# Reordering the second and third iterations of a software-pipelined attention: context keys in a bank of their own

### Which function is being tuned?

```python
# 1. self attention on layernorm(x), one head of 256
q, k, v = x @ Wq + bq, x @ Wk + bk, x @ Wv + bv
dist_sq = q_sq[:, :, None] + k_sq[:, None, :] - 2.0 * qk
attn = softmax(exp(-dist_sq), axis=-1)
x = x + (attn @ v) @ Wo + bo
# 2. cross attention, 16 heads of 16, keys and values from ctx_1024
q = layernorm(x) @ Wq + bq;  k = ctx @ Wk + bk;  v = ctx @ Wv + bv
energy = where(mask == 0, neg, einsum('nqhd,nkhd->nhqk', q, k))
x = x + softmax(energy / sqrt(16)) @ v @ Wo + bo
# 3. the two best of 8 experts (256 -> 1024 -> 256) for each token
x = x + sum over the two of weight * (relu(xs @ W1[e] + b1[e]) @ W2[e] + b2[e])
```

### What does the change do?

The context of batch 0 is split already in the first iteration, and `ck` of batch 0 is the first product of the second iteration, in bank 7. In the second iteration the transposition `xcT` and the cross queries `cq` of batch 0 come before the values (`st_value`) of batch 1 and before the cross values of batch 0. The third iteration gets a function of its own. In it `xnT` of batch 2, `ck` of batch 1 and the radial output of batch 1 stand ahead of the first scores of batch 0, and the projections of batch 2 and `cq` of batch 1 stand between the score steps; `k` of batch 2 goes to bank 7, `q` of batch 2 stays in bank 1, and both read the transposed rows from the third buffer. Some waits follow the new banks.

```diff
@@ -733,6 +733,7 @@
     at(-1, st_query_norms)
     if name != "tensor":
         at(-2, st_transpose, "xnT")
+    at(-1, st_context)
     at(-1, st_rbf)
     at(-1, st_rbf_split)
     combine_values(core, name, eng, 2)
@@ -747,50 +748,119 @@
     if name != "gpsimd":
         setup_over_of(core, name, eng)
     if name == "tensor":
+        eng.wait_ge(core.E["const_vec"], 6)
+        at(0, st_project, "ck")
         at(0, st_rbf_out)
         at(-1, st_project, "k")
         at(-1, st_project, "q")
-        eng.wait_ge(core.E["const_vec"], 6)
-        at(0, st_project, "ck")
+        at(0, st_transpose, "xcT")
         at(-1, st_key_norms)
+        at(0, st_project, "cq")
         at(-1, st_value)
-        at(0, st_transpose, "xcT")
         eng.wait_ge(core.E["const_vec"], len(weight_pieces(core)))
         at(0, st_cross_value)
+    elif name == "scalar":
+        split_weights(core, name, eng, 6, 2, "weights_last", 16 * 2)
+        at(0, st_project, "ck")
+        at(-1, st_project, "k")
+        at(0, st_transpose, "xcT")
+        at(-1, st_project, "q")
         at(0, st_project, "cq")
-    elif name == "scalar":
-        at(0, st_context)
-        split_weights(core, name, eng, 6, 2, "weights_last", 16 * 2)
-        at(-1, st_project, "k")
-        at(-1, st_project, "q")
-        at(0, st_project, "ck")
         at(-1, st_query_norms)
         at(-1, st_value)
-        at(0, st_transpose, "xcT")
-        at(0, st_project, "cq")
     elif name == "vector":
-        at(0, st_context)
+        split_weights(core, name, eng, 6, 1, "weights_last", 16 * 2)
+        at(0, st_project, "ck")
+        split_weights(core, name, eng, 7, 1, "weights_last", 16 * 2)
         at(0, st_rbf_out)
         at(0, st_moments, 1)
+        at(-2, st_moments, 0)
+        at(0, st_normalise, 1)
         at(-1, st_project, "k")
-        at(0, st_normalise, 1)
+        at(0, st_transpose, "xcT")
+        at(-1, st_key_norms)
         at(-1, st_project, "q")
-        split_weights(core, name, eng, 6, 1, "weights_last", 16 * 2)
-        at(0, st_project, "ck")
-        at(-1, st_key_norms)
-        split_weights(core, name, eng, 7, 1, "weights_last", 16 * 2)
+        at(0, st_project, "cq")
         at(-1, st_value)
-        at(0, st_transpose, "xcT")
         at(0, st_cross_value)
-        at(0, st_project, "cq")
-        at(-2, st_moments, 0)
     elif name == "gpsimd":
         at(0, st_moments, 1)
+        at(-2, st_moments, 0)
         at(-1, st_project, "k")
         at(-1, st_project, "q")
         at(-1, st_query_norms)
         at(0, st_rbf_out)
         at(-1, st_normalise, 0)
+
+
+def third_iteration(core, name, eng, it):
+
+    at = stages(core, name, eng, it)
+    if name == "tensor":
+        at(0, st_rbf)
+        at(-1, st_transpose, "xnT")
+        at(0, st_project, "ck")
+        at(0, st_rbf_out)
+        eng.wait_ge(core.E["masks_turned"], 16 * 6)
+        quad(at, 0)
+        at(-1, st_project, "k")
+        quad(at, 1)
+        at(0, st_transpose, "xcT")
+        at(-1, st_project, "q")
+        quad(at, 2)
+        at(0, st_project, "cq")
+        quad(at, 3)
+        at(-1, st_key_norms)
+        quad(at, 4)
+        at(-1, st_value)
+        for i in range(5, 8):
+            quad(at, i)
+        at(0, st_cross_value)
+        at(1, st_maxima)
+    elif name == "scalar":
+        at(0, st_context)
+        at(0, st_rbf)
+        at(-1, st_transpose, "xnT")
+        at(0, st_project, "ck")
+        at(-1, st_project, "k")
+        at(0, st_transpose, "xcT")
+        at(-1, st_project, "q")
+        at(0, st_project, "cq")
+        at(-1, st_query_norms)
+        at(-1, st_value)
+        at(1, st_maxima)
+    elif name == "vector":
+        at(-1, st_normalise, 0)
+        at(0, st_context)
+        at(0, st_rbf_split)
+        at(-1, st_transpose, "xnT")
+        at(0, st_project, "ck")
+        at(0, st_rbf_out)
+        at(0, st_moments, 1)
+        at(1, st_scores, 0)
+        at(0, st_normalise, 1)
+        at(-1, st_project, "k")
+        at(1, st_scores, 1)
+        at(0, st_transpose, "xcT")
+        at(1, st_scores, 2)
+        at(-1, st_project, "q")
+        at(0, st_project, "cq")
+        at(1, st_scores, 3)
+        at(-1, st_key_norms)
+        at(1, st_scores, 4)
+        at(-1, st_value)
+        for i in range(5, 8):
+            at(1, st_scores, i)
+        at(1, st_maxima)
+        at(-2, st_moments, 0)
+        at(0, st_cross_value)
+    elif name == "gpsimd":
+        at(-1, st_normalise, 0)
+        at(0, st_moments, 1)
+        at(0, st_rbf_out)
+        at(-1, st_project, "k")
+        at(-1, st_project, "q")
+        at(-1, st_query_norms)
         at(-2, st_moments, 0)
 
 
@@ -825,9 +895,10 @@
     if it.v == 0:
         second_iteration(core, "tensor", eng, it)
         return
+    if it.v == 1:
+        third_iteration(core, "tensor", eng, it)
+        return
     at(0, st_rbf)
-    if it.v == 1:
-        eng.wait_ge(core.E["masks_turned"], 16 * 6)
     at(3, st_heads_transposed)
     quad(at, 0)
     at(0, st_rbf_out)
...
@@ -1235,12 +1315,14 @@
         "xnT": (core.xn, 1, 0), "hT": (core.heads, 2, 2),
         "xcT": (core.xn_cross, 2, 0),
     }[which]
-    if which == "xnT" and ahead(b):
+    if which == "xnT" and b.v in (1, 2):
         bank, res = 5, 2
     done, hi, lo = (core.e[x] for x in (f"p_{which}", f"{which}_hi", f"{which}_lo"))
     ps = core.psum[bank]
     if name == "tensor":
-        if which == "xnT" and not ahead(b):
+        if which == "xnT" and beside(b):
+            core.e["xnT_lo"].wait(eng, b.back(1))
+        elif which == "xnT" and not ahead(b):
             bank_free(eng, b, (core.e["x2"], 4, 0), (core.e["x1"], 1, 1))
         elif which == "hT" and b.v < NB - 1:
             bank_free(eng, b, (core.e["e1"], -3, 1), (core.e["gate"], 1, 0))
@@ -1254,7 +1336,9 @@
         done.at(mm)
     elif name == "scalar":
         done.wait(eng, b)
-        if which == "xnT" and not ahead(b):
+        if which == "xnT" and beside(b):
+            core.e["p_v"].wait(eng, b.back(1), 0)
+        elif which == "xnT" and not ahead(b):
             core.e["p_cq"].wait(eng, b.back(1), 0)
         elif which == "hT":
             core.e["p_y2"].wait(eng, b.back(1), 0)
@@ -1288,6 +1374,16 @@
 def ahead(b):
 
     return b.v == 1
+
+
+def beside(b):
+
+    return b.v == 2
+
+
+def early_context(b):
+
+    return b.v < 2
 
 
 def products(eng, out, pairs, start=False, stop=False):
@@ -1310,18 +1406,30 @@
     moved = which in ("q", "k") and ahead(b)
     if moved:
         bank, tr = {"q": 4, "k": 3}[which], 2
+    elif which in ("q", "k") and beside(b):
+        bank, tr = {"q": 1, "k": 7}[which], 2
+    elif which == "ck" and early_context(b):
+        bank = 7
     ps = core.psum[bank]
     if name == "tensor":
         if moved and which == "q":
             eng.wait_ge(core.E["output_bias"], 1)
         elif moved:
             eng.wait_ge(core.E["value_lo"], 1)
+        elif which == "q" and beside(b):
+            core.e["x1"].wait(eng, b.back(1), 1)
         elif which == "q":
             bank_free(eng, b, (core.e["xnT_lo"], 0, 0))
+        elif which == "k" and beside(b):
+            core.e["ck_split"].wait(eng, b.back(1))
         elif which == "k":
             bank_free(eng, b, (core.e["cq_split"], 1, 1))
+        elif which == "cq" and early_context(b):
+            core.e["x1"].wait(eng, b, 0)
         elif which == "cq":
             core.e["ck_split"].wait(eng, b)
+        elif which == "ck" and early_context(b):
+            core.e["ck_split"].wait(eng, b.back(1))
         elif which == "ck":
             core.e["x1"].wait(eng, b, 0)
         w_hi, w_lo = core.w[m, "W" + n]
@@ -1393,7 +1501,7 @@
 
 
 def st_value(core, name, eng, b, it):
-    ps, tr = core.psum[2 if b.v > 1 else 6], 2 if ahead(b) else 0
+    ps, tr = core.psum[2 if b.v > 1 else 6], 2 if b.v in (1, 2) else 0
     if name == "tensor":
         if ahead(b):
             core.e["v_split"].wait(eng, b.back(1))
@@ -1420,7 +1528,7 @@
 
 
 def st_key_norms(core, name, eng, b, it):
-    ps = core.psum[3 if ahead(b) else 0]
+    ps = core.psum[{1: 3, 2: 7}.get(b.v, 0)]
     if name == "tensor":
         core.e["k_split"].wait(eng, b, 1)
         core.e["k_norm"].wait(eng, b)
@@ -1574,7 +1682,7 @@
         core.e["ksq"].wait(eng, b.back(-1))
         core.e["q_split"].wait(eng, b.back(-1))
     elif b.v == 0 and i == 1:
-        core.e["xnT_lo"].wait(eng, b.back(-1))
+        core.e["xnT_lo"].wait(eng, b.back(-2))
         core.e["v_split"].wait(eng, b.back(-1))
     if b.v in (0, NB - 1):
         if i >= 2:
@@ -1615,7 +1723,10 @@
 def st_maxima(core, name, eng, b, it):
     ps = core.psum[0 if b.v < NB - 1 else 2]
     if name == "tensor":
-        bank_free(eng, b, (core.e["ksq"], -2, 0), (core.e["cq_split"], -1, 1), (core.e["hT_lo"], 2, 0))
+        if b.v == 0:
+            core.e["cq_split"].wait(eng, b.back(-1))
+        else:
```

(12 more changed lines are left out.)

### What does the profiler show before the change?

The page is one execution under the profiler, slowest core; times in us unless marked ns, Lnnn a source line. Parts: engine busy times, 40 slices in busy tenths (PEclk is TensorE's granted clock), DMA queues, the critical chain, the costliest instruction groups (busy, mean ns, idle before and its releaser), DMA issues.

```text
span 615.7 us, 16538 instructions
## 1 busy us (share of the span) xinstructions
PE 554.7 (90%) x5587; PEld 483.8 (79%) x5588; DVE 358.9 (58%) x841; ACT 329.3 (53%) x726; POOL 234.9 (38%) x301
## 2 busy tenths in 40 slices
PE   3865989999999999978976899999999999999991
PEld 3854767777777777644555899999999999999991
DVE  4665776868686877767567886573233233233231
ACT  4550357574656656514733944555655655655650
POOL 6352131323231412100525554426446555455432
PEclk9897999999999999986975999999999999999997
DMA  7666644453618070840456856657667767667741
GB/s 219 164 87 132 74 65 60 68 91 54 105 42 117 22 137 5 129 147 20 150 180 230 266 163 174 179 170 232 191 175 230 193 175 220 202 177 220 199 94 19
DMA packets 56172, 85.90 MB, mean 140 GB/s; under 512 B 6704, under 2 KB 44880, under 8 KB 56112
## 3 DMA queue, kind: packets, MB, share of 16 engines
q1 hardware_dynamic: 46848, 73.98, 46.9%
q0 software_dynamic: 7872, 10.33, 9.0%
q10 hardware_dynamic: 1392, 0.79, 0.5%
HBM read 62.44 MB, written 9.31 MB: 117 GB/s over the span
## 4 chain that ended last, share of the span: by engine, by line
PE 77%; DVE 8%; ACT 5%; DMA 3%; issue 3%; SPq 1%; POOL 1%; POOLq 0%; ACTq 0%; DVEq 0%
PE pair L2453 21%; PE bank L2493 17%; PE bank L1296 16%; PE bank L1702 4%; PE pair L1557 4%; PE pair L1667 4%; DVE row_max L1610 2%; PE pair L1598 2%; PE bank L2417 2%; PE bank L1252 1%; DMA exp_ring<-L_attn_Wo 1%; PE bank L1797 1%; DMA q_stack<-cq_lo 1%; ACT prob L1478 1%; ACT p_hi L1481 1%
## 5 line engine op out<-in xcount | busy, mean ns | idle before, releaser
L2453 PE MATMUL pair<-slots_t,w_now 128*128 128x128 f32 x1248 | 146.6, 276 | 0.0
L2453 PEld LDWEIGHTS pair<-slots_t,w_now 128*128 128x128 f32 x1248 | 143.4, 193 | 0.0
L2463 ACT ACTIVATE hid<-pair,b_tile 128x128 f32<-128x128 f32 x312 | 88.6, 367 | 53.7 <-PE pair L2453 53.7
L2473 DVE TENSOR_TENSOR hid_lo<-hid,hid_hi 128x1024 fp32r<-128x1024 f32 x39 | 47.8, 1227 | 104.4 <-ACT hid_hi L2470 104.4
L2406 POOL DMA_INDIRECT out<-y,scatter_now x39 | 63.0, 1614 | 111.1 <-DMA out<-y,scatter_now 70.4
L1610 DVE TENSOR_REDUCE row_max<-pair 128x4 f32<-128x1024 f32 x64 | 78.0, 1222 | 24.4 <-PE pair L1598 24.3
L2493 PE MATMUL bank<-experts_w,hid_hi 128*128 x624 | 82.5, 284 | 0.0
L1684 ACT ACTIVATE exp_ring<-pair 128x1024 f32<-128x1024 f32 x64 | 64.9, 1027 | 23.7 <-PE pair L1667 20.9
L2493 PEld LDWEIGHTS bank<-experts_w,hid_hi 128*128 128x128 f32 x624 | 75.7, 188 | 0.0
L2391 POOL DMA_INDIRECT slots_in<-xn_rows,gather_now x39 | 43.6, 1118 | 25.9 <-POOL gather_now L2388 15.5
L2470 ACT ACTIVATE hid_hi<-hid 128x512 fp32r<-128x512 f32 x78 | 49.3, 632 | 4.7
(11 more groups left out here) (318 smaller groups left out, 1046.3 us busy)
## 6 DMA issues: line engine op xcount, KB each, us to landing
w_now<-L_ffn_W SPq DMA_DIRECT2D x39, 1024.0 KB, 5.0
experts_w<-L_ffn_W SPq DMA_DIRECT2D x8, 1024.0 KB, 7.7
k_stack<-ck_hi SPq DMA_DIRECT2D x32, 128.0 KB, 4.3
q_stack<-cq_hi SPq DMA_DIRECT2D x32, 128.0 KB, 4.3
ctx_in<-ctx SPq DMA_DIRECT2D x8, 256.0 KB, 2.8
k_stack<-ck_lo SPq DMA_DIRECT2D x16, 128.0 KB, 5.3
q_stack<-cq_lo SPq DMA_DIRECT2D x16, 128.0 KB, 4.9
out<-x SPq DMA_DIRECT2D x7, 256.0 KB, 5.3
```

Source lines behind the costliest of these rows:

```text
L2453: mm = eng.matmul(banks[half][:, f * P:(f + 1) * P], core.w1_now[b.p][:, c, start:start + P], core.slots_t[b.p][:, c, :], start=c == 0, st ...
L2463: act = eng.activation(core.hid[:, g, :], banks[half][:, f * P:(f + 1) * P], ACT.Relu, bias=core.b1_tile[b.p][:, g:g + 1])
L2473: core.m["hid_lo"].at(eng.tensor_tensor(core.hid_lo[b.p][:, :, :], core.hid[:, :, :], core.hid_hi[b.p][:, :, :].bitcast(F32), ALU.subtract))
```

### What were the times without the change?

| what | value |
|---|---|
| median of 3 runs | 616.42 us (613.39 to 618.71) |
| the profiled execution: its time | 617.46 us |
| its span | 615.7 us |
| TensorE (PE) busy | 554.7 us, 90% |
| VectorE (DVE) busy | 358.9 us, 58% |
| ScalarE (ACT) busy | 329.3 us, 53% |
| GpSimd (POOL) busy | 234.9 us, 38% |
| chain that ended last, PE share | 77% |
| the same, DVE, ACT, DMA | 8%, 5%, 3% |
| mean granted clock of TensorE | 0.951 |

### What was expected?

The prediction took the filling pipeline to be bound by the transfer of batch 0's cross queries. Gains of 4 us before the first scores and 7 us in the third iteration made 11 us: 605.5 us, range 601.5 to 611.

### Did it help?

Run time went down by 1.1%.

The changed kernel took 610.28 us as the median of 10 runs (607.54 to 613.09), the kernel before 617.44 us in 10 runs beside it (613.39 to 619.07). The ratio is 0.9894 with a 95% interval of 0.9868 to 0.992, so some 6.5 us less. The profiled execution took 613.09 us with a span of 611.3 us. It lies at the upper end of its ten, so its span is only 4.4 us shorter than that of before.

The account below looks back on a forecast made before the run.

Parts of the forecast that it names:

- The bound: While the pipeline fills, a transfer binds: TensorE idles 7.78 us until the last cross queries of batch 0 land.
- The first term: Queries leave about 5 us sooner, so batch 0's first scores start at about 46 us in place of 50.15: 4 us gained.
- The second term: Third iteration, its idle stretch filled and VectorE's work about 3.5 us less, lasts about 22 us, not 29.4: 7 us gained.
- The sum: Earlier first scores, 4 us, and a shorter third iteration, 7 us: 11 us gained in all.
- The clause that all after it shifts whole: What follows the third iteration is bound by TensorE in the same order and should shift whole.
- The other side: DMA engines 0.95 busy from 40 to 50 us: earlier issues only queue, first scores open some 3 us later, 619 us.

### Why the prediction held in its outcome, and where its sizes were off

**The main cause.** The kernel became faster because TensorE's wait of 7.78 us for the cross queries is filled with work of the third iteration (a transposition, the keys of batch 1, the radial output). The radial output and these keys alone took 4.4 us behind the first scores in the kernel before, and the third iteration became 4.0 us shorter. With that iteration's order alone the kernel took 611.42 us against 617.89, a ratio of 0.9898; the whole change gives 0.9894. With the second iteration's order alone it took 614.10 us, a ratio of 0.9946. No run parts the filling from the rest of the third iteration's new order.

**The outcome.** The forecast was 605.5 us with a range up to 611, and 610.28 us is just inside it. The gain of 1.06% (0.8% to 1.3%) is only just over the 1% to which the forecast gave a chance of 0.78.

**The bound, named rightly.** The prediction said that the filling of the pipeline is bound by the transfer of the queries. After the change the first scores follow the radial output with no wait, this transfer is no longer in the chain that ended last, and the next iteration opens at 72.91 us in place of 79.58.

**The first term, 4 us by first scores at 46 us: measured 2.6, at 47.52 us.** The queries were to leave 5 us sooner and left 3.0 us sooner (38.39 against 41.40 us). About 3 us is what the values and cross values, now behind them, take on TensorE. The other 2 us, from earlier keys and a shorter wait for the normalised rows, did not come. The forecast didn't ask what would stand where the keys and values had been. Nothing did: TensorE waits 2.23 us for the normalised rows, which come no sooner for the new order (31.48 against 30.83 us in two profiles with the clock at 1.00). In these two profiles the new order sends the queries 3.0 us sooner too, at 36.32 in place of 39.35 us. So the clock alone doesn't explain the missing 2 us. It costs both sides: the kernel before ran at half speed from about 26.5 to 29.6 us, and the changed one from 33.7 to about 40.3 us. With 12 spare products in the new wait the clock stayed at 2.4 GHz, the queries left at 36.66 us, and the first scores opened at 45.43 us. That this is near the forecast 46 is in part luck, as the 50.15 us from which the forecast counted held the loss of clock of its own profile.

**The second term, 7 us by a third iteration of 22 us: measured 4.0, as it lasts 25.4 us.** The granted clock got no term. Where the profiled run had the full clock, the iteration took 22.0 us (third iteration's order alone) and 22.5 us (spare products). In these two the first scores waited 1.5 and 1.0 us for the queries behind the radial output, so from the end of the radial output it is about 23.5 us against 25.4, and some 2 us go with the clock and the waits. In the changed kernel it has a wait of 2.71 us, then products at half speed, with a granted clock of 0.83 from 50 to 60 us. Part of that wait is a collision: the normalisation took 2.07 us beside an addition of GpSimd (1.67 us beside the same addition with the spare products) and 0.74 us when that was put later, but moving it changed no time that can be measured (ratio 0.9887).

**The sum, 11 us: measured 6.5 to 7.** Both terms were too large. The new wait for the normalised rows, which the forecast did not see, and the lower clock behind it make up most of the difference. With the spare products in the new wait, on one chip, the kernel took 606.41 us against 611.77 for the change alone and 618.96 for the kernel before. So some 12 us were there to be had, and leaving the new wait empty cost some 5 of them. In the profiles 5.0 us of this are there when the next iteration opens (67.88 against 72.91 us). The clause that all after it shifts whole held in the steady iterations: the last transposition of maxima comes 5.9 us earlier.

**The other side, that the transfers would only queue and the first scores open 3 us later, did not come.** The DMA engines were no less busy (1.10 from 40 to 50 us, 0.95 before), but the issues moved 3 us earlier. With the second iteration's order alone the queries left at 36.32 us and the first scores opened at 45.08 us, 8.8 us later, as in the kernel before (41.40 and 50.15 us).

The Trainium skill, "TensorE: Matmul & The Clock Gate", section "Part 1: The HAM clock gate", says that the clock of the array follows how busy it has lately been, at two levels only. The trace agrees in direction: 1.2 GHz behind the waits, 2.4 GHz once the spare products fill one.

### What carries over to other kernels?

When a stage is moved earlier, look at what it leaves behind: a stage that hid a wait of 2 us can be worth more in its old place, since a wait on TensorE may also halve the speed of what follows. Read the granted clock in stretches of 10 us or less beside each forecast by durations, and ask at which level those durations were taken: the profile from which one counts can hold a loss of its own. Where a new wait can't be filled with real work, try a few spare products: 1.4 us of them were worth about 5 us here.

### What did the runs show of the hardware?

- A wait of one length does not always bring the clock down. Behind the wait of 2.0 to 2.2 us ahead of the cross transposition the lower level came within about 1 us in three profiles. In a fourth, with the second iteration's order alone, TensorE kept its full speed until its next, longer wait. And a wait of 2.85 us was followed by full speed in the profile with the third iteration's order alone. In the same profile a wait of 1.83 us ahead of the radial output of batch 0, at 25.30 us, was followed by full speed, while the same wait of 1.83 us in the kernel before, at 25.86 us, was followed by products at half speed.
- The clock differs from run to run of one kernel and takes the time with it: six runs of the changed kernel had mean granted clocks of 0.963 down to 0.947, with 608.55 us at 0.963 and 614.21 us at 0.947. The same page of the Trainium skill, in the same section, says that the number of matmuls of one kernel that run at the lower level varies between runs. The mean granted clocks here agree, and the two times are 0.9% apart.
- An instruction of VectorE can stand still while GpSimd works. In the changed kernel the first of two normalising instructions started at 51.23 us, just behind an addition of GpSimd (51.16 to 52.42 us), and took 1.34 us in place of 0.41; the second started at 52.49 us. The Trainium skill, "SBUF — State Buffer", section "SBUF: two separate sides", has it that the two engines share one pair of ports under an exclusive lock; the trace agrees, with 2.07 us against 0.74 us for both instructions.
